# Attention outputs by transposes instead of gathering matmuls, the eviction of the value sums moved from VectorE to ScalarE, and tables built inside the first tile

## The edit

- The outputs are turned by four 128x128 transposes with all quarters; the 0/1 matrix is gone. The eviction of the value sums before it has no mask now, and ScalarE does it after the exponentials of the half tile's fourth step.
- VectorE spreads the reciprocal sums over four columns of which the own quarter's is not zero, and multiplies all 512 turned columns by them.
- GpSimd multiplies the last context row by weights spread in the same way, adds both buffers of 512 columns, and folds 512 to 256 to 128.
- The tables are computed on TensorE in steps 3 and 5 of the first tile, in the PSUM buffer of the value sums, and evicted by VectorE in steps 4 and 6. The first tile's context loads are issued ahead of the weights. The logarithm of the decay runs before the first queries and keys are evicted, and two memsets come after the second placement of queries.

```diff
 # GpSimd
+                    pool.wait_ge(p_last, m + 1)
                     pool.tensor_tensor(last_x[:, :, :, :],
                                        last_all[:, h, :, :].rearrange("p j (g q d) -> p (j g) q d", g=NQ, q=HQ),
-                                       block_of[:, :].unsqueeze(1).unsqueeze(3).to_broadcast([P, HB * NQ, HQ, DK]),
+                                       last_p[:, :, :].unsqueeze(3).to_broadcast([P, HB * NQ, HQ, DK]),
+                                       ALU.mult).then_inc(o_last, 1)
+                def fold(t, h):
+                    m, n = 2 * t + h, HB * NQ
                     pool.wait_ge(o_n, m + 1)
                     pool.wait_ge(o_last, m + 1)
+                    pool.tensor_tensor(last_x[:, :, :, :], last_x[:, :, :, :], own_x[:, :, :, :], ALU.add).then_inc(o_sum, 1)
+                    pool.wait_ge(o_sum, m + 1)
+                    pool.tensor_tensor(pair_x[:, :, :, :], last_x[:, :, 0:2, :], last_x[:, :, 2:4, :], ALU.add).then_inc(o_pair, 1)
+                    pool.wait_ge(o_pair, m + 1)
+                    if h == 0 and not (isinstance(t, int) and t == 0):
+                        pool.wait_ge(o_t, t)
+                    pool.tensor_tensor(O_n[:, :, n * h:n * (h + 1)].rearrange("p d u -> p u d"),
+                                       pair_x[:, :, 0, :], pair_x[:, :, 1, :], ALU.add).then_inc(o_both, 1)
...
                 power(0, 0)
-                power(0, 1)
-                pool.wait_ge(dve_set, 1)
-                place_queries(0, 0, 0, 1, q_first)
-                place_queries(0, 0, 1, HB)
...
+                pool.wait_ge(dve_set, 1)
+                place_queries(0, 0, 0, 1, q_first)
+                power(0, 1)
+                place_queries(0, 0, 1, HB)
 # TensorE, turn_out
                     for j in range(HB):
-                        i = pe.matmul(MISC[:, 32 * j:32 * j + 32], O_m[:, j, :], gather_d[:, :, :].rearrange("p g d -> p (g d)"),
-                                      start=True, stop=True)
+                        i = pe.transpose(MISC[:, j * P:(j + 1) * P], O_m[:, j, :], ident[:, :])
                     i.then_inc(o_ps, 1)
...
+                def tables(n):
+                    if n == 0:
+                        pe.wait_ge(dve_set2, 8)
+                        pe.wait_ge(w2_in, 16 * 8)
+                        pe.matmul(TAB_LAG, turn_l[:, :, :].rearrange("p q l -> p (q l)"), lag_p[:, :], start=True, stop=True)
+                        pe.transpose(TAB_B, brow[:, :], ident[0:3, 0:3])
+                        pe.wait_ge(b1_in, 16)
+                        pe.transpose(TAB_B1, b1_rows[:, :], ident[0:NE * FH, 0:NE * FH]).then_inc(pe_set2, 1)
+                    else:
+                        pe.wait_ge(dve_set2, 11)
+                        pe.matmul(TAB_OUT, bcol[:, 2:3].to_broadcast([P, P]), W["o"][:, :], start=True, stop=False)
+                        pe.matmul(TAB_OUT, ones_row[:, :], bo_row[:, :], start=False, stop=True).then_inc(pe_set2, 1)
...
+                        if fresh and s in (3, 5):
+                            tables(s // 2 - 1)
 # ScalarE
+                def keep_sums(t, h):
+                    m = 2 * t + h
+                    act.wait_ge(av_ps, HB * (m + 1))
+                    if not (isinstance(t, int) and t == 0 and h == 0):
+                        act.wait_ge(o_ps, m)
+                    act.activation(O_m[:, :, :], AV[:, :, :], ACT.Copy).then_inc(o_m, 1)
...
+                        if s % HSTEPS == AV_STEP and not (fresh and s < HSTEPS):
+                            keep_sums(*((t, 0) if s > HSTEPS else (t - 1, 1)))
 # VectorE
+                def spread_shares(t, h):
+                    m = 2 * t + h
+                    dve.wait_ge(rden_set, m + 1)
+                    dve.tensor_tensor(own_p[:, :, :], rden[:, :].unsqueeze(2).to_broadcast([P, HB * NQ, HQ]),
+                                      block_of[:, :].unsqueeze(1).to_broadcast([P, HB * NQ, HQ]), ALU.mult).then_inc(own_set, 1)
...
-                def keep_sums(t, h):
-                    m = 2 * t + h
-                    dve.wait_ge(av_ps, HB * (m + 1))
-                    dve.tensor_tensor(O_m[:, :, :].rearrange("p j (q l) -> p j q l", q=HQ),
-                                      AV[:, :, :].rearrange("p j (q l) -> p j q l", q=HQ),
-                                      hh_of[:, :].unsqueeze(1).unsqueeze(3).to_broadcast([P, HB, HQ, L]), ALU.mult).then_inc(o_m, 1)
+                    dve.scalar_tensor_tensor(last_p[:, :, :], E[:, h, :, S - 1].unsqueeze(2).to_broadcast([P, HB * NQ, HQ]),
+                                             mask_col[:, 0:1], own_p[:, :, :], ALU.mult, ALU.mult).then_inc(p_last, 1)
...
-                    dve.tensor_tensor(O_n[:, :, HB * NQ * h:HB * NQ * (h + 1)].rearrange("p d u -> p u d"),
-                                      MISC[:, 0:P].rearrange("p (u d) -> p u d", d=DK),
-                                      rden[:, :].unsqueeze(2).to_broadcast([P, HB * NQ, DK]), ALU.mult).then_inc(o_n, 1)
+                    dve.tensor_tensor(own_x[:, :, :, :], MISC[:, :].rearrange("p (u q d) -> p u q d", q=HQ, d=DK),
+                                      own_p[:, :, :].unsqueeze(3).to_broadcast([P, HB * NQ, HQ, DK]), ALU.mult).then_inc(o_n, 1)
```

More of the change, by code:

```diff
@@ L30 @@
 HSTEPS = STEPS // 2
+AV_STEP = 3
 DECAY = -0.25
@@ L46, in perceiver_layer @@
         own_of = sb("own_of", [P, 2, HQ])
-        gather_d = sb("gather_d", [P, NQ, DK])
         hh_of = sb("hh_of", [P, HQ])
@@ L62, in perceiver_layer @@
         w2_in, pool_set2, pe_set2, act_set2, dve_set2 = (sem(n) for n in ("w2_in", "pool_set2", "pe_set2", "act_set2", "dve_set2"))
-        w3_in, b1_in, pool_set3, pe_set3, dve_set3 = (sem(n) for n in ("w3_in", "b1_in", "pool_set3", "pe_set3", "dve_set3"))
+        w3_in, b1_in, pool_set3, dve_set3 = (sem(n) for n in ("w3_in", "b1_in", "pool_set3", "dve_set3"))
         W = {n: sb(f"W{n}", [P, D]) for n in "qkvo"}
@@ L116, in perceiver_layer @@
             last_all = sb1("last_all", [P, 2, HB, D])
-            last_p = sb1("last_p", [P, HB * NQ])
+            last_p = sb1("last_p", [P, HB * NQ, HQ])
             last_x = sb1("last_x", [P, HB * NQ, HQ, DK])
-            last_y = sb1("last_y", [P, HB * NQ, 2, DK])
-            last_v = sb1("last_v", [P, HB * NQ, DK])
-            last_o = sb1("last_o", [P, HB * NQ, DK])
+            own_x = sb1("own_x", [P, HB * NQ, HQ, DK])
+            pair_x = sb1("pair_x", [P, HB * NQ, 2, DK])
             xh = sb1("xh", [P, 2, D])
@@ L136, in perceiver_layer @@
             rden = sb1("rden", [P, HB * NQ])
+            own_p = sb1("own_p", [P, HB * NQ, HQ])
             Et = sb1("Et", [P, HSTEPS, 2, KT, HQ * L])
@@ L158, in perceiver_layer @@
             et_ps, et_sb = sem1("et_ps"), sem1("et_sb")
-            p_last, v_last, o_last, o_both = sem1("p_last"), sem1("v_last"), sem1("o_last"), sem1("o_both")
+            p_last, o_last, o_sum, o_pair, o_both = (sem1(n) for n in ("p_last", "o_last", "o_sum", "o_pair", "o_both"))
             q_first = sem1("q_first")
             av_ps = sem1("av_ps")
-            rden_set = sem1("rden_set")
+            rden_set, own_set = sem1("rden_set"), sem1("own_set")
             o_m, o_ps, o_n, o_t, x1 = (sem1(n) for n in ("o_m", "o_ps", "o_n", "o_t", "x1"))
@@ L181, in perceiver_layer @@
             fm = sb1("fm", [L, S])
-            MISC2, MISC3 = ETP
+            TAB_LAG, TAB_B, TAB_B1, TAB_OUT = AV[:, 0, 0:L], AV[:, 0, 64:67], AV[:, 1, 0:NE * FH], AV[:, 2, :]
             def run_tiles(steps, eng):
@@ L244, in _ @@
                 load_ctx(sp, 0, 0)
+                load_x(sp, 0, 1)
+                load_ctx(sp, 0, 1)
+                load_last(sp, 0, 1)
                 for n, src in zip("qkvo", (Wq, Wk, Wv, Wo)):
@@ L250, in _ @@
                 sp.dma_start(b1_rows[:, :], b1.rearrange("e (a f) -> (e a) f", a=FH)).then_inc(b1_in, 16)
-                load_x(sp, 0, 1)
-                load_ctx(sp, 0, 1)
-                load_last(sp, 0, 1)
                 load_ctx(sp, 0, 2)
@@ L331, in add_last @@
                     pool.wait_ge(o_last, m + 1)
-                    mine = O_n[:, :, n * h:n * (h + 1)].rearrange("p d u -> p u d")
-                    pool.tensor_tensor(mine, mine, last_o[:, :, :], ALU.add).then_inc(o_both, 1)
+                    pool.tensor_tensor(last_x[:, :, :, :], last_x[:, :, :, :], own_x[:, :, :, :], ALU.add).then_inc(o_sum, 1)
[6 more added lines that the diff above has]
+                                       pair_x[:, :, 0, :], pair_x[:, :, 1, :], ALU.add).then_inc(o_both, 1)
                 def add_tile(t):
@@ L346, in steps @@
                             place_queries(*((t, 1) if h == 0 else (t + 1, 0)))
+                        if fresh and h == 0:
+                            pool.memset(Kbd[:, :, :, :], 0.0).then_inc(pool_set2, 1)
+                            pool.memset(Vbd[:, :, :], 0.0).then_inc(pool_set2, 1)
                         if h == 1 and not fresh:
@@ L352, in steps @@
```

(97 more changed lines are left out.)

## The program it belongs to

```python
def xattn(queries, keys, values, mask):      # keys = values = ctx, S = 257
    q = queries.reshape(B, L, H, -1); k = keys.reshape(B, S, H, -1); v = values.reshape(B, S, H, -1)
    scores = einsum('blhe,bshe->bhls', q, k) / sqrt(8)
    A = softmax(scores) * mask
    return einsum('bhls,bshd->blhd', A, v).transpose(0, 2, 1, 3).reshape(B, L, -1)

x = x + xattn(layernorm(x), ctx, ctx, mask)
x = x + self_attn(layernorm(x))              # power-law decay mask, biases bq bk bv bo
x = x + experts(x)                           # top 2 of 8, b1, gelu, b2, layernorm
```

## Baseline

| | us |
|---|---|
| median of 3 runs | 1053.57 (1051.38 to 1054.31) |
| profiled execution, its time / its span | 1050.45 / 1048.7 |
| busy in the span: TensorE / VectorE / ScalarE / GpSimd | 927.9 / 840.0 / 648.9 / 606.9 |
| VectorE, eviction of the value sums (line 640), each | 0.68 |
| VectorE, outputs divided by the sums (line 652), each | 0.38 |
| ScalarE, eviction of 512 columns of keys (line 533), each | 0.60 |
| ScalarE, idle ahead of the exponentials of a half tile's fifth step | 1.49 |

### Profiler output for the unedited kernel

The page is one execution under the profiler, slowest core; times in us unless marked ns, Lnnn a source line. Parts: engine busy times, 40 slices in busy tenths (PEclk is TensorE's granted clock), DMA queues, the critical chain, the costliest instruction groups (busy, mean ns, idle before and its releaser), DMA issues. The chain is left out here.

```text
span 1048.7 us, 25999 instructions
## 1 busy us (share of the span) xinstructions
PE 927.9 (88%) x7666; PEld 815.4 (78%) x7666; DVE 840.0 (80%) x2152; ACT 648.9 (62%) x2006; POOL 606.9 (58%) x531
## 2 busy tenths in 40 slices
PE   3959999999999999999948888878899888888983
PEld 2848888888888888888848888778788787878872
DVE  5747787878788787878758887886499999999995
ACT  2626566656666566666536666666477777767674
POOL 4335555655555564556344444443477777877786
PEclk9979999999999999999969998999999999999997
DMA  4021212212221212221400000000000000000000
GB/s 119 25 74 56 58 50 65 55 47 60 55 65 43 65 55 52 56 65 54 142 1 1 0 0 0 0 0 1 1 2 10 5 10 5 10 5 6 9 5 16
DMA packets 48676, 35.34 MB, mean 34 GB/s; under 512 B 3660, under 2 KB 48392, under 8 KB 48648
## 3 DMA queue, kind: packets, MB, share of 16 engines
q1 hardware_dynamic: 48648, 35.00, 12.2%
HBM read 32.88 MB, written 2.10 MB: 33 GB/s over the span
## 5 line engine op out<-in xcount | busy, mean ns | idle before, releaser
L551 ACT ACTIVATE E<-SC,neg_max 128x257 f32<-128x257 f32 x512 | 238.4, 471 | 161.2 <-DVE neg_max L613 161.1
L425 PE MATMUL SC<-Kt,Qbd 128*128 128x257 f32 x1024 | 279.6, 396 | 1.0 <-ACT E L551 0.8
L613 DVE TENSOR_REDUCE neg_max<-SC 128x2 f32<-128x514 f32 x256 | 177.0, 691 | 86.6 <-PE SC L425 75.2
L425 PEld LDWEIGHTS SC<-Kt,Qbd 128*128 128x128 f32 x1024 | 176.9, 193 | 31.4 <-issue 14.1
L301 POOL TENSOR_TENSOR Qbd<-Qt,head_scaled 128x2048 f32<-128x2048 f32 (+2 forms) x33 | 145.1, 4398 | 80.0 <-ACT Qt L541 80.0
L621 DVE TENSOR_TENSOR Et<-ETP,mask_T 128x512 f32<-128x512 f32 x256 | 174.0, 680 | 15.0 <-PE ETP L439 14.9
L439 PE MATMUL ETP<-ident,E 128*128 128x128 f32 x1024 | 156.1, 275 | 0.0
L1371 PE MATMUL PO<-W,hid 128*128 128x128 f32 x1024 | 138.2, 278 | 18.8 <-ACT hid L1412 18.7
L1371 PEld LDWEIGHTS PO<-W,hid 128*128 128x128 f32 x1024 | 131.4, 192 | 29.0 <-issue 21.5
L1436 ACT ACTIVATE Y<-Z,zb,zs 128x128 f32<-128x128 f32 x256 | 111.0, 485 | 60.1 <-DVE zb L1591 60.1
L439 PEld LDWEIGHTS ETP<-ident,E 128*128 128x128 f32 x1024 | 125.3, 142 | 20.5 <-issue 0.4
(11 more groups left out here) (161 smaller groups left out, 1579.1 us busy)
## 6 DMA issues: line engine op xcount, KB each, us to landing
V<-in_ctx_dram SPq DMA_DIRECT2D x64, 256.0 KB, 2.9
last_all<-in_ctx_dram SPq DMA_DIRECT2D x32, 256.0 KB, 5.0
xh<-in_x_dram SPq DMA_DIRECT2D x32, 64.0 KB, 3.7
X<-in_x_dram SPq DMA_DIRECT2D x32, 64.0 KB
out_dram<-Xo SPq DMA_DIRECT2D x64, 32.0 KB, 1.5
W<-in_L_ffn_w_dram SPq DMA_DIRECT2D x1, 1024.0 KB
W<-in_L_ffn_w_dram SPq DMA_DIRECT2D x2, 512.0 KB
last_row<-in_ctx_dram SPq DMA_DIRECT2D x32, 2.0 KB
```

What stands on the lines that cost most here:

```text
L425: i = pe.matmul(SC[s % 2][:, u, 0:S], Qbd[:, h, jj, g:g + HQ, :].rearrange("p q l -> p (q l)"), Kt[:, h, jj, 0:S], start=True, stop=True)
L551: i = act.activation(E[:, h, u0 + u, :], SC[s % 2][:, u, 0:S], ACT.Exp, bias=neg_max[:, s % 2, u:u + 1], accum_out=den[:, h, u0 + u:u0 + u ...
L613: dve.tensor_reduce(neg_max[:, s % 2, :], SC[s % 2][:, :, 0:S], AX.X, ALU.max, negate=True).then_inc(max_sb, 1)
```

## A guess before measuring

The prediction took TensorE to bound the first stage. From 1053.6 us it took 10 for the outputs and 7 for the start and added 2 for the stage's end: 1038.6, predicted as 1039 us, 8 in 10 between 1030 and 1047.

## Measured

Faster: a run takes 1.5% less time than it did.

The changed kernel takes 1034.86 us (median of 4 runs, 1034.22 to 1035.16). The kernel before took 1052.47 us on the same chip (4 runs, 1050.59 to 1054.31). The ratio is 0.9846, 95% interval 0.9821 to 0.9870: 17.6 us less.

What follows compares the result with a forecast made beforehand.

Steps and rivals of the forecast that it cites:

- TensorE sets the pace of the first stage: Cross-attention stage, about 20 to 520 us: TensorE busy 389.90 of 390.00 us, so time leaving it and its new waits count.
- 12.5 us saved on TensorE, of which 10 kept: Output turn: transposes 0.43 against 0.82 us, 0.39 less in each of 32 half tiles; key turn's wait leaves 10 us.
- VectorE: nearly nothing: First stage: VectorE gives up the 0.68 us eviction, gets about 0.3 us wider choice and some 0.3 us small operations.
- The start, forecast at 7 us: First scores, at 19.85 us before, no longer wait for tables; second placement, low clock and 2 us table work remain.
- The end of the stage, forecast at 2 us lost: GpSimd's fold needs sums of 512 and 256 columns before its last addition: about 2 us longer, nothing hiding it.
- The way to a slower kernel: Half tiles: longer fold and wider choice cost 0.8 us against 0.39 gained, start gives 5: near 1062 us; slower 0.05.

## Review

### Why the prediction was right

**The cause.** The kernel is 17.6 us faster, 1034.86 against 1052.47 us, for two reasons that add. The first scores start 11.5 us earlier, because the tables (with loads, query placement and the logarithm rearranged for it) no longer stand ahead of them on TensorE: with the old start put back the kernel took 1044.5 us, so the new start is worth about 9.7 us. And the output turn, which transposes a half tile's outputs, takes TensorE 0.44 instead of 0.82 us in each of 32 half tiles, in a stage where TensorE is busy nearly all the time: the change with the old start was 7.4 us under the kernel before. The runs with the old start spread over 6 us, so this split is good to a few us. With ordinary matmuls in place of the transposes and nothing else changed, the turn took 0.90 us and the kernel 1040.4 us.

**TensorE sets the pace of the first stage: right.** It was forecast from TensorE's 389.90 busy us in 390.00, and a length added to TensorE alone, by ordinary matmuls in place of the transposes, came out in the time. It added 0.46 us in each of 32 half tiles, 14.7 us, and the kernel took 5.5 us longer: most of the rest fell into a wait that the changed kernel has on TensorE in every half tile anyway, described next.

**12.5 us saved on TensorE, of which 10 kept: right in kind, a little too large.** The saving itself was sized well: 0.38 us at the output turn of a half tile against a forecast of 0.39. Another 0.09 us at the scores behind it was not counted. A tile went from 30.38 to 29.88 us, so 0.25 us per half tile stays, or 8 us over 32. The wait that eats the rest was named beforehand: the key turn, which transposes the next keys into the same PSUM buffer, must wait until VectorE has multiplied the 512 turned columns (the choice of the own quarter). It was put at 2.5 us in all; by the trace it costs about 0.2 us of each half tile more than before, some 6 us over 32. Moving that choice ahead of one eviction on VectorE took the wait away and gave 1026.1 us, 8.75 us less.

**"VectorE: nearly nothing": right only for its sum, and the sum was the wrong measure.** VectorE's busy time hardly changed (840.0 to 839.2 us). But what counts is when it gets to the choice. With the eviction left on VectorE, 0.68 us in each half tile on an engine that is idle a fifth of the time, TensorE stood idle for 0.70 us ahead of the key turn and the kernel took 1053.4 us, no faster than before. A tile took 31.08 us in that kernel against 30.38 before: with the eviction on VectorE the transposes make the stage slower by some 11 us over 16 tiles, and the new start hides it. The move to ScalarE, which was idle for 1.49 us at that place, is what lets the transposes pay with VectorE's order as it is; an eviction left on VectorE together with an earlier choice was not measured.

**The start, forecast at 7 us: too small.** The first scores came 11.47 us earlier (8.38 against 19.85). Given back were 1.2 us for tables inside the first tile, where 2 had been counted, and about 1.5 us right at the start: the second scores came 3.91 us after the first, against 2.42 us with the old start (19.96 and 22.38). The forecast had GpSimd's second query placement (8.15 to 11.54) hold the scores themselves. What it held was VectorE, whose normalisation took 3.41 us beside it (8.22 to 11.63), and with it the turn of the normalised rows on TensorE, which stands ahead of the second scores and came at 11.68. What remains is 8.7 us at the end of the stage by the traces, 9.7 by the medians.

**The end of the stage, forecast at 2 us lost: right.** From VectorE's last eviction of probabilities to its first instruction of the second stage it was 6.64 us before (522.73 to 529.37) and is 8.52 us now (502.50 to 511.02). Timeline of the changed kernel:

```profile
502.50 1.29 DVE L637 TENSOR_TENSOR Et<-ETP,mask_T 128x512 f32<-128x512 f32 x2 [0.72 <-PE ETP L438]
...
506.66 1.26 POOL L325 TENSOR_TENSOR last_x<-last_x,own_x 128x512 f32<-128x512 f32 x1 [0.92 <-DVE own_x L665]
508.00 0.73 POOL L327 TENSOR_TENSOR pair_x<-last_x 128x256 f32<-128x256 f32 x1
508.81 0.46 POOL L331 TENSOR_TENSOR O_n<-pair_x 128x128 f32<-128x128 f32 x1
...
511.02 0.49 DVE L842 BATCH_NORM_STATS2 stat<-X 128x6 f32<-128x128 f32 x2 [1.27 <-PEq L104]
```

GpSimd's two new sums, 1.26 and 0.73 us, stand there with nothing beside them.

**Not foreseen: the first tile's idle stretch.** In all six profiles TensorE stands still for 9.1 to 11.2 us at the start of the second tile, because VectorE waits for input rows that are issued behind 16 issues of the residual, 12.5 to 13.2 us long on the queue. In the kernel before, the eviction of the value sums stood behind that wait in VectorE's order, so the output turn came after it. Timelines of the kernel before, of the changed one, and of the changed one with the eviction back on VectorE:

```profile
74.13 1.91 PE L462 MATMUL MISC<-gather_d,O_m 128*128 128x32 f32 x8 [11.24 <-DVE O_m L640]
```

```profile
63.99 2.08 PE L424 MATMUL SC<-Kt,Qbd 128*128 128x257 f32 x4 [9.82 <-ACT E L557]
```

```profile
64.27 1.11 PE L461 MATMUL MISC<-ident,O_m 128*128 128x128 f32 x4 [9.17 <-DVE O_m L653]
```

With the eviction on ScalarE the output turn comes ahead of the pause; after it, the granted clock is 0.50, the 1.2 GHz level (74 to 80 us in the kernel before, behind 11.24 us without TensorE work), and the turn took 1.91 us in place of 0.98. The pause itself is 1.4 us shorter than before in the changed kernel, but with the eviction back on VectorE it was no longer than that (9.17 us), so its length is not shown to come from the move. By the tile transposes the first tile's results are 3.9 us earlier with the new outputs and the old start (78.2 against 82.1 us), and 1.3 us later with the eviction back on VectorE than in the changed kernel (70.9 against 69.6). With one profile of each, these sizes are readings and not measurements.

**The sum.** 15 us less was forecast and 17.6 measured. The terms were the right ones, but that the total came so close is partly luck: some 2 us too much at the outputs stood against some 2 too little at the start, and the gain of up to 4 us in the first tile was in no term.

**What the profiles don't settle.** The first stage ends 18.35 us earlier in the profiled execution, but its span is only 15.3 us shorter: the two later stages took 3.0 us more, in the same code. In the six traces these stages took from 519.3 to 523.4 us, whatever the first stage did, and 16 runs of the kernel before alone spread from 1048.0 to 1054.9 us. So it is put down to differences between executions, which is not shown further; the medians, 17.6 us apart, are the measure.

**The way to a slower kernel** was seen in a longer fold on GpSimd (its sums over the own quarter's columns) holding VectorE's tile transpose, and the wider choice holding the key turn, 0.8 us per half tile together. The second came true, at 0.2 us; the transpose was not held in the steady tiles. The 1062 us given for it leave out the 2 us at the end of the stage.

### What to carry to other kernels

Where one engine is busy all the time, price what an operation takes from it by start to start, and then look for the next thing on that engine that waits for the changed chain: here 0.2 of 0.47 us per half tile were lost at the next user of the same PSUM buffer, and an order change on VectorE, which adds no work, brought 8.75 us. An engine that is idle a fifth of its time may have no room at the one place that counts; put the operation into the engine that is idle right there: the same eviction cost 18.5 us more on VectorE than on ScalarE. Tables that nobody needs in the first microseconds belong behind the first work of the limiting engine.

### What the hardware showed that was not expected

A 32-column gathering matmul in float32 costs nearly what a 128-column one does: four took 0.82 us (304.96 to 305.78) and four with 128 columns against the identity 0.90 us (291.47 to 292.37), so the time doesn't follow the columns there. Four transposes of the same 128 columns took 0.44 us, half of that, and have 4 records in place of 8. The Trainium skill, "TensorE: Matmul & The Clock Gate", section "Terms", gives the transpose mode as four times faster for float32; the runs here show a factor of 2.05, and the measurement decides.

A small VectorE operation can last as long as a GpSimd operation beside it. In the changed kernel the normalisation of 128x128 that takes 0.35 us at 4.85 us took 3.41 us, 8.22 to 11.63, while GpSimd's placement ran from 8.15 to 11.54. The cast of 32x32 took 3.37 us in the kernel before, beside a placement, and 0.16 us in the changed one, ahead of it. The Trainium skill, "SBUF — State Buffer", section "SBUF: two separate sides", says that GpSimd and a VectorE operation in a two-port mode (or with two inputs in SBUF) share a pair of ports as an exclusive lock, and that the one that comes second is blocked for the whole instruction. The trace agrees: the normalisation began 0.07 us after the placement and ended 0.09 us after it. Which mode VectorE was in, the trace doesn't show.
